# Three gathered tiles in four chunks fetched row by row through SyncE and ScalarE, in place of one in two

**Profile.** One profiled execution on the slowest core, in us unless ns is written; L12 is line 12 of the kernel. 1 busy time (PEld: TensorE's weight loads), 2 busy tenths in 40 slices (PEclk: granted clock), 3 DMA queues, 4 the chain that ended last, 5 costly groups with the idle time before them and its releaser, 6 DMA issues.

```text
span 3887.5 us, 71399 instructions
## 1 busy us (share of the span) xinstructions
PE 3174.8 (82%) x15646; PEld 2155.2 (55%) x15646; DVE 2668.5 (69%) x6635; ACT 1317.0 (34%) x2373; POOL 2900.8 (75%) x3088
## 2 busy tenths in 40 slices
PE   7888888888887878788888887888788888887887
PEld 6555555555555555555555555555555555555554
DVE  5777667666667667667666667667667666667666
ACT  4333333333333333333333333333333333333332
POOL 6777777777777777777777777777777777777775
PEclk9999888898888898888898888898888898888888
DMA  8222222222222222222222222222222222222221
GB/s 245 59 60 61 61 61 64 64 64 66 65 66 65 62 66 65 66 65 65 64 64 66 65 66 65 62 65 65 65 65 65 64 64 65 65 66 65 62 68 53
DMA packets 264842, 265.93 MB, mean 68 GB/s; under 512 B 117907, under 2 KB 215302, under 8 KB 264438
## 3 DMA queue, kind: packets, MB, share of 16 engines
q0 software_dynamic: 98272, 201.46, 20.2%
q1 hardware_dynamic: 151652, 55.20, 5.6%
q10 hardware_dynamic: 14642, 6.85, 0.6%
HBM read 241.41 MB, written 28.21 MB: 69 GB/s over the span
## 4 chain that ended last, share of the span: by engine, by line
POOL 69%; issue 24%; PE 3%; SPq 1%; DMA 1%; DVE 1%; POOLq 0%; ACT 0%; ACTq 0%; DVEq 0%
POOL rows L670 69%; SPq L407 1%; PE win_ps L826 1%; DMA x_ring<-in_x 1%; PE w_ps L717 1%; PE hid_ps L781 0%; PE w_ps L804 0%; PE hid_ps L785 0%; SPq L403 0%; PE hid_ps L708 0%; PE row_ps L741 0%; PE w_ps L800 0%; POOLq L332 0%; POOLq L658 0%; POOLq L660 0%
## 5 line engine op out<-in xcount | busy, mean ns | idle before, releaser
L670 POOL DMA_INDIRECT rows<-projected,idx x2905 | 2741.1, 944 | 891.1 <-issue 885.7
L1029 ACT ACTIVATE h<-hid_ps,bias 128x448 f32<-128x448 f32 x896 | 566.8, 633 | 1338.7 <-PE hid_ps L785 922.3
L804 PE MATMUL w_ps<-w_diag,h 128*128 128x256 f32 x3136 | 936.9, 423 | 0.0
L826 PE MATMUL win_ps<-msg,one_hot 128*64 128x256 f32 x6250 | 800.1, 388 | 0.0
L781 PE MATMUL hid_ps<-emb,w_groups 128*128 128x224 f32 x1792 | 555.1, 483 | 298.4 <-DVE emb L1261 293.9
L1331 DVE TENSOR_TENSOR dot<-rows,own_ps 128x1344 f32<-128x1344 f32 (+1 forms) x227 | 346.3, 1525 | 580.7 <-DMA rows<-projected,idx 580.6
L804 PEld LDWEIGHTS w_ps<-w_diag,h 128*128 128x128 f32 x3136 | 656.1, 216 | 146.5 <-issue 34.3
L781 PEld LDWEIGHTS hid_ps<-emb,w_groups 128*128 128x128 f32 x1792 | 468.1, 270 | 396.6 <-issue 313.9
L800 PE MATMUL w_ps<-b_rows,ones_bf 128*128 128x512 bf16 (+1 forms) x896 | 352.8, 394 | 379.6 <-DVE msg L1352 369.5
L826 PEld LDWEIGHTS win_ps<-msg,one_hot 128*64 128x64 f32 x6250 | 400.5, 136 | 472.6 <-issue 326.3
L1343 DVE TENSOR_TENSOR msg<-w_ps,rows 128x256 f32<-128x256 f32 (+1 forms) x896 | 343.6, 383 | 201.2 <-PE w_ps L804 200.8
(11 more groups left out here) (151 smaller groups left out, 2380.0 us busy)
## 6 DMA issues: line engine op xcount, KB each, us to landing
stage<-projected SPq DMA_DIRECT2D x6048, 0.5 KB
rows<-projected,idx POOLq DMA_INDIRECT x2905, 2.5
stage<-projected ACTq DMA_DIRECT2D x864, 0.5 KB
old_sum<-node_sum SPq DMA_DIRECT2D x112, 64.0 KB
node_sum<-new_sum SPq DMA_DIRECT2D x112, 64.0 KB
node_sum<-in_x SPq DMA_DIRECT2D x1, 6250.0 KB, 24.0
x_ring<-in_x ACTq DMA_DIRECT2D x24, 256.0 KB, 4.8
projected<-proj SPq DMA_DIRECT2D x24, 256.0 KB, 4.8
```

Of the source, the lines that this page charges most:

```text
L670: pool.indirect_dma_start(rows[b][h][:, v - h * HALF_V, :], None, rows_of[:, :], bass.IndirectOffsetOnAxis(ap=column[:, v:v + 1], axis=0))\
L804: last = nc.tensor.matmul(bank[:, 2 * P * j:2 * P * (j + 1)], h2[b][:, t * P:(t + 1) * P], w2_diag[:, :], start=False, stop=j == len(pairs ...
L826: last = nc.tensor.matmul(win_ps[s * WINDOW:(s + 1) * WINDOW, 0:MSG], one_hot[b][:, v, :], msg[h][:, v - h * HALF_V, 0:MSG], start=v < 2, ...
L1029: nc.scalar.activation(to[:, i * HCOL:(i + 1) * HCOL], hid_ps[n % 2][:, 0:HCOL], ACT.Silu, bias=bias01[:, layer:layer + 1]).then_inc(hid_c ...
```

**Old kernel.**

- time, median of 3: 3891.0 us
- time of the profiled execution: 3889.39 us
- span of the profiled execution: 3887.5 us
- PE busy: 3174.8 us (82%)
- DVE busy: 2668.5 us (69%)
- ACT busy: 1317.0 us (34%)
- POOL busy: 2900.8 us (75%)
- mean granted TensorE clock: 0.891
- chain that ended last: POOL 69%, issue 24%, PE 3%

**Task.**

```python
xs = s @ W_up0 / 32 ** 0.5                 # s, v: scalar and vector part of x
xv = einsum('nmc,mk->nkc', v, W_up1) / 32 ** 0.5
h = silu(emb(r) @ mlp_w0 + mlp_b0); h = silu(h @ mlp_w1 + mlp_b1)
w = (h @ mlp_w2 + mlp_b2).reshape(-1, 4, 32)
ss, vv = xs[senders], xv[senders]          # the gather: one row of 512 B for each edge
m0, m3 = w[:, 0] * ss, w[:, 3] * (vv . Y1) / SQ3
m1, m2 = w[:, 1] * ss * Y1, w[:, 2] * vv
msg = segment_sum([m0, m3, m1, m2], receivers)
out = layernorm(x + (msg @ W_out) / 16)
```

**Change tried.** Loops go over four chunks instead of two. In a group of four chunks, the last tile of chunks 1, 2 and 3 comes through one of three stages, with an offset list and a semaphore each. SyncE fetches stages 0 and 1, 64 rows in each chunk; ScalarE fetches stage 2, 32 rows in each chunk. Over the kernel 26 groups of four have three staged tiles each, 78 tiles, where 54 pairs had one each. The first 8 chunks instead of 6 take their indices from `idx_first`, and the register load of the window's node has no bounds check any more.

```diff
--- before.py
+++ after.py
@@ -33,13 +33,13 @@
 NODE_GROUPS = NODE_TILES // NG
 SHORT = NODE_TILES - NODE_GROUPS * NG
 RING = 4
-SP_ROWS = 112
-ACT_ROWS = P - SP_ROWS
 ROW_BYTES = 4 * FEAT
-SHARING = CHUNKS // 2 - 2
+QUAD = 4
+STAGES = QUAD - 1
+SHARING = CHUNKS // QUAD - 2
 RAW = ((0, 0), (0, 1), (1, 0))
 RAW_GROUPS = 4
-FIRST = 6
+FIRST = 2 * QUAD
 FRONT = 3
 
 
@@ -49,7 +49,7 @@
 
 
 LAST_PARTS = (((0, 8, 1), (8, HALF_V, 2)), ((0, 8, 2), (8, 12, 2), (12, HALF_V, 2)))
-assert 2 * LAST_B <= 8 and CHUNKS % 2 == 0 and NODE_GROUPS % RING == 0 and LAG % 2 == 0
+assert 2 * LAST_B <= 8 and CHUNKS % QUAD == 0 and NODE_GROUPS % RING == 0 and LAG % QUAD == 0
 
 
 def spread(ap, axis, n):
@@ -146,10 +146,10 @@
         left_col = [sb(f"left_col{b}", [P, V], I32) for b in range(2)]
         window_off = [sb(f"window_off{b}", [P, 1]) for b in range(2)]
         idx = [sb(f"idx{b}", [P, V], I32) for b in range(2)]
-        sender_list = sb("sender_list", [1, P], I32)
-        offset_list = sb("offset_list", [1, P], I32)
+        sender_list = sb("sender_list", [1, STAGES, P], I32)
+        offset_list = [sb(f"offset_list{i}", [1, P], I32) for i in range(STAGES)]
         window_node = sb("window_node", [1, CHUNKS], I32)
-        stage = sb("stage", [P, FEAT])
+        stage = [sb(f"stage{i}", [P, FEAT]) for i in range(STAGES)]
         one_hot = [sb(f"one_hot{b}", [P, V, WINDOW]) for b in range(2)]
         square = sb("square", [P, 3, V])
         norm2 = sb("norm2", [P, V])
@@ -254,8 +254,7 @@
         nodes_loaded = sem("nodes_loaded")
         senders_loaded = sem("senders_loaded")
         offsets_ready = sem("offsets_ready")
-        sp_gathered = sem("sp_gathered")
-        act_gathered = sem("act_gathered")
+        fetched = [sem(f"fetched{i}") for i in range(STAGES)]
         staged = sem("staged")
         turn_open = sem("turn_open")
         cast_ready = sem("cast_ready")
@@ -322,18 +321,23 @@
 
 
 
+            def one(c, norms):
+                body(c // 2, c % 2, c, norms, c // QUAD, c % QUAD)
+
+            def four(q, norms):
+                for j in range(QUAD):
+                    body(2 * q + j // 2, j % 2, None, norms, q, j)
+
             for c in range(FIRST):
-                body(c // 2, c % 2, c, False)
-            with eng.Fori(FIRST // 2, LAG // 2) as k:
-                body(k, 0, None, False)
-                body(k, 1, None, False)
-            for c in range(LAG, LAG + 2):
-                body(c // 2, c % 2, c, True)
-            with eng.Fori(LAG // 2 + 1, CHUNKS // 2 - 2) as k:
-                body(k, 0, None, True)
-                body(k, 1, None, True)
-            for c in range(CHUNKS - 4, CHUNKS):
-                body(c // 2, c % 2, c, True)
+                one(c, False)
+            with eng.Fori(FIRST // QUAD, LAG // QUAD) as q:
+                four(q, False)
+            for c in range(LAG, LAG + QUAD):
+                one(c, True)
+            with eng.Fori(LAG // QUAD + 1, CHUNKS // QUAD - 2) as q:
+                four(q, True)
+            for c in range(CHUNKS - 2 * QUAD, CHUNKS):
+                one(c, True)
 
         def after(k, b, steps=1):
 
@@ -385,38 +389,48 @@
 
         table_bytes = table.rearrange("n f -> (n f)").bitcast(U8)
 
-        def in_stage(at):
-
-            return at is None or 1 <= at // 2 <= SHARING
-
-        def stages_next(at):
-
-            return at is None or at // 2 + 1 <= SHARING
-
-        def by_pool(k, b, h):
-
-            return 16 * (HALF_V - 1) * k + 16 if b == 1 and h == 1 else 16 * HALF_V * k
-
-        def fetch_rows(eng, engine, signal, first, end):
-
-            for j in range(first, end, 16):
+        def in_stage(at, j):
+
+            return j > 0 and (at is None or 1 <= at // QUAD <= SHARING)
+
+        def fills(at, ahead=1):
+
+            return at is None or 1 <= at // QUAD + ahead <= SHARING
+
+        def by_pool(k, at, q, j, h):
+
+            if h == 0:
+                return 16 * HALF_V * k
+            if at is not None:
+                return 16 * sum(HALF_V - in_stage(c, c % QUAD) for c in range(j % 2, at, 2))
+            return 16 * (((2 * HALF_V - 2) * q + 2 if j % 2 else (2 * HALF_V - 1) * q + 1) + (HALF_V - j % 2) * (j // 2))
+
+        def fetch_rows(eng, engine, i, first, end):
+
+            for r in range(first, end, 16):
                 _, offsets = nc.values_load_multi_w_load_instructions(
-                    offset_list[0:1, j:j + 16], engines=[engine], min_val=0, max_val=(NODES - 1) * ROW_BYTES,
+                    offset_list[i][0:1, r:r + 16], engines=[engine], min_val=0, max_val=(NODES - 1) * ROW_BYTES,
                     skip_runtime_bounds_check_because="an edge's sender is a node")
-                for i, offset in enumerate(offsets):
-                    eng.dma_start(stage[j + i:j + i + 1, :].bitcast(U8),
+                for n, offset in enumerate(offsets):
+                    eng.dma_start(stage[i][r + n:r + n + 1, :].bitcast(U8),
                                   table_bytes[bass.ds(offset, ROW_BYTES)].rearrange("(a f) -> a f", a=1))\
-                       .then_inc(signal, 16)
+                       .then_inc(fetched[i], 16)
 
         @block.sync
         def _(sp):
-            def fetch(first, end):
-                fetch_rows(sp, mybir.EngineType.SP, sp_gathered, first, end)
-
-            def load_senders(k):
-
-                sp.dma_start(sender_list[0:1, :], src2[bass.ds((2 * k + 1) * V + V - 1, 1), :])\
-                  .then_inc(senders_loaded, 16)
+            def fetch(at, j, part):
+
+                i, half, ahead = ((1, 1, 0), (0, 0, 1), (0, 1, 1), (1, 0, 1))[j]
+                if fills(at, ahead):
+                    fetch_rows(sp, mybir.EngineType.SP, i, 64 * half + part.start, 64 * half + part.stop)
+
+            def load_senders(q):
+
+                first = ((QUAD * q + 1) * V + V - 1) * P
+                each = src[bass.ds(first, 2 * CHUNK + P)]
+                for i in range(STAGES):
+                    sp.dma_start(sender_list[0:1, i, :], each[i * CHUNK:i * CHUNK + P].rearrange("(a n) -> a n", a=1))\
+                      .then_inc(senders_loaded, 16)
 
             def load_rows(k, b, at):
                 c = 2 * k + b
@@ -512,7 +526,8 @@
             def windows(c, n):
 
                 _, nodes = nc.values_load_multi_w_load_instructions(
-                    window_node[0:1, bass.ds(c, n)], engines=[mybir.EngineType.SP], min_val=0, max_val=NODES - 1)
+                    window_node[0:1, bass.ds(c, n)], engines=[mybir.EngineType.SP], min_val=0, max_val=NODES - 1,
+                    skip_runtime_bounds_check_because="an edge's receiver is a node")
                 return [node_sum[bass.ds(node, P), :] for node in nodes]
 
             def save_window(c, window):
@@ -523,39 +538,33 @@
                 sp.wait_ge(turn_ln[4], turn + 1)
                 sp.dma_start(out[bass.ds(turn * P, P), :], ln_out[half][:, :]).then_inc(ln_saved[half], 16)
 
-            def chunk(k, b, at, norms):
+            def chunk(k, b, at, norms, q, j):
                 c = 2 * k + b
                 if norms and has_next(at):
                     sp.dma_start(ln_in[b][:, :], node_sum[bass.ds((c - LAG) * P, P), :]).then_inc(ln_loaded[b], 16)
-                if b == 0 and stages_next(at):
-                    load_senders(k + 1)
+                if j == 0 and fills(at):
+                    load_senders(q + 1)
                 sp.wait_ge(left_ready, c + 1)
+                sp.sem_inc(turn_open, 1)
                 n = T + LAST_B if at == CHUNKS - 1 else V
                 sp.dma_start(leftover[:, bass.ds(c * V, n)], left_col[b][:, 0:n]).then_inc(left_saved[b], 16)
-                if b == 1 and stages_next(at):
-                    fetch(48, 80)
+                if j in (1, 3) and fills(at):
+                    sp.wait_ge(offsets_ready, STAGES * q + (j + 1) // 2)
+                    sp.sem_inc(turn_open, 1)
+                fetch(at, j, slice(0, 16))
                 if norms and from_chunk(at, LAG + 1) and has_next(at):
                     save_turn(c - LAG - 1, 1 - b)
-                if stages_next(at):
-                    if b == 0:
-                        sp.wait_ge(offsets_ready, k + 1)
-                        sp.sem_inc(turn_open, 1)
-                        fetch(0, 32)
-                    else:
-                        fetch(80, SP_ROWS)
+                fetch(at, j, slice(16, 32))
                 if has_next(at, 3):
                     load_rows(*after(k, b, 3), None if at is None else at + 3)
+                fetch(at, j, slice(32, 64))
                 if from_chunk(at, 1):
                     before, window = windows(c - 1, 2)
                     save_window(c - 1, before)
-                    if b == 0 and stages_next(at):
-                        fetch(32, 48)
                     sp.wait_ge(window_saved, 16 * c)
                 else:
                     window, = windows(0, 1)
                     sp.wait_ge(sums_started, 32)
```

(62 more changed lines are left out.)

**Effect.** Change in run time: +8.1%.

The kernel after takes 4208.67 us (median of four, 4199.03 to 4214.09) beside 3890.75 us before: a ratio of 1.0812, 95% interval 1.0799 to 1.0825. It is slower by 318 us. The profiled execution took 4214.09 us, its span is 4212.3 us.

A forecast was written before the change was run, and what follows sets the result against it. ScalarE was taken to bound the kernel at 38.3 us a chunk: 104 x (38.3 - 34.3) = 416 us more, some 4307 us in all. A little off for a chain that shrinks more gave 4270 us, from 4120 to 4430.

The forecast's parts named there:

- GpSimd sets the pace before: GpSimd's row gathering, 1.25 us a tile, about 34.3 us a chunk before and 33.9 after, with the other engines waiting.
- 24 fewer tiles for GpSimd: GpSimd's gathering: 78 tiles staged instead of 54, so it loses 24 tiles of 1.25 us, 30 us.
- ScalarE's stretch from the end of a chunk's last silu to the deviation: ScalarE between chunks: copies, offsets, 32 row issues and a table load, estimated at 15.8 us.
- The 32 issues: ScalarE's row issuing in each chunk: 5.45 us for 16 rows, about 1.8 for the next offsets, 5.45 again.
- The copies and offsets ahead: ScalarE's work between the last silu and its row issues: 1.8 us.
- The chain ahead of that stretch: ScalarE from a chunk's deviation to its last silu: 25.2 us, able to shrink by up to 2.7 us.
- VectorE's wait ahead of `one_hot` for `win_ps`: VectorE's wait inside a chunk, 2.7 us, which would be gone because win_ps would be done by then.
- ScalarE's chunk is the two together: ScalarE's whole chunk: 25.2 - 2.7 + 15.8 = 38.3 us, above GpSimd's 33.9; 416 us over 104 chunks.
- a chain that closes up further: ScalarE's chain inside a chunk shrinks by more than 2.7 us; a little was taken off for it.
- SyncE is left with almost no slack: SyncE's issuing: 64 rows a chunk take 24 us, and other issues leave almost no slack in 34 us.
- ScalarE keeps up after all: ScalarE's chain inside a chunk closes to under 19 us, GpSimd keeps the pace, 3861 us; faster was given 0.06.

**Why the prediction was right, and where it missed.**

The main cause of the measured outcome is ScalarE: 32 row DMAs in each chunk occupy its in-order stream for 12.4 us, so that its chunk grows to 37.5 us, and GpSimd, which set the pace at 34.3, waits for it by way of the indices that VectorE makes. With ScalarE's single rows cut from 32 to 16 a chunk, and one DMA of 16 neighbouring rows in place of the others, the kernel took 3905 us instead of 4209; with SyncE's cut from 64 to 32 in the same way instead, it took 4209.3, no change.

Point by point:

- **GpSimd sets the pace before, 34.3 us a chunk, and 33.9 with the tiles taken off it.** Right: 34.3 us, measured over 80 chunks, and 34.1 with both issuers' single rows halved. The sums are a little off: 27.5 and 27.25 tiles of 1.25 us are 34.4 and 34.1.
- **24 fewer tiles for GpSimd are worth 24 x 1.25 = 30 us.** Right as a quantity, and hidden in the result. With both issuers' single rows halved the kernel took 3862.5 us, 0.92% under the kernel before on that chip, with an interval of 0.76 to 1.09%; 30 us are 0.77%.
- **ScalarE's stretch from the end of a chunk's last silu to the deviation of the layer norm that opens its next chunk: 15.8 us.** Close: in one chunk of the profile after it is 2050.25 - 2035.50 = 14.75 us. The 32 issues took 12.43 us where 12.7 was worked out. The copies and offsets ahead took 0.9 us instead of 1.8, as the list that ScalarE reads in this chunk had been written long before. The mean from 800 to 3700 us is 15.3, because of something that the sum put at nothing: in every fourth chunk, where the loop returns, 2.7 to 2.9 us pass between the last issue and the table load, and 0.1 in the others. That is 0.7 us a chunk.
- **The chain ahead of that stretch, from the deviation to the last silu, shrinks from 25.2 us by at most 2.7.** Mis-sized, on the small side: it went to 2035.50 - 2013.62 = 21.9 us, 3.3 less (on the mean from 800 to 3700 us from 25.9 to 22.2). VectorE's wait ahead of `one_hot` for `win_ps` fell from 299.5 us to 14.2 as forecast, and with it ScalarE's first wait for `hid_ps`, from 2.40 to 0.97 us. But ScalarE's waits for VectorE's small results ahead of the silus (0.87 for `r_clip` to none, 1.08 to 0.31 for `norm`) closed as well.
- **ScalarE's chunk is the two together, 38.3 us, and 104 chunks at 4.0 us more make 416 us.** The term was mis-sized by 0.8 us: 37.5 us. It is a mean of unequal chunks: 36.6, 36.8, 37.8 and then 39.2 for the one with the loop's return in it. 104 x (37.5 - 34.3) = 333 us; measured 318. That the two lie so close is in part luck: the first twenty chunks lose 80 us, 4 us each, and some 13 us come back at the end. The prediction took some off the sum for a chain that closes up further and gave 4270, 61 us too much, inside its range.
- **SyncE is left with almost no slack.** Right, and more so than the prediction used. For the case that ScalarE keeps up after all, the prediction gave the pace back to GpSimd, at 3861 us, and that step was wrong: with ScalarE's issues taken out altogether, and only the two stages of SyncE left, the kernel still took 3931 us, and with ScalarE at 16 rows 3905. SyncE's four chunks take 140 to 141 us there against GpSimd's 136 to 138, so the pace would have stopped at SyncE's 35.0 us a chunk. Only with SyncE's single rows halved too did it go back to GpSimd, and the time to 3862.5 us.

The Trainium skill, page "Perfetto Trace Analysis", section "What "DMA-bound" means", says that a kernel can be bound by an issuing engine whose sequencer track is solid with DMA slices. The trace comes near it for SyncE in the kernel with 16 single rows on ScalarE: its slices fill 25.8 of 33.5 us, with no pause over 1.5 us. For ScalarE it does not take a solid track: in the kernel after its row slices fill 12.4 of 37.5 us, and it sets the pace because its other work has to wait behind them. The same page, section "DMA Optimizations", says that balancing DMAs across the engines that can issue them may help where issuing is the bottleneck. Here it did not: the kernel in which ScalarE issues a third of the single rows is 278 us slower than the one in which it issues none and GpSimd gathers those tiles.

**What to carry to other kernels.**

An engine at 34% busy time is not two thirds free: before giving it DMAs to issue, read in its timeline how long one pass of its in-order stream is from its first result to its last (25.2 us here), add the issues (0.39 us a row with its register loads), and compare the sum with the pace: with 32 rows it is 37.6 us against GpSimd's 34.3, with 16 rows 31.4. It is an estimate, as waits inside the pass close up and a table load or a loop's return is added. Look then at the next issuer in the same way, since taking the first limit away leads straight to the second: three limits lay here within 10%, ScalarE with 32 rows at 37.5, SyncE with 64 at 35.0 and GpSimd at 34.1 us a chunk.

**What the runs showed of the hardware.**

A longer wait of TensorE brings a slower start. The chunk before and the chunk after, in stretches (from:to, length, busy us of PE, PEld, DVE, ACT and POOL with instructions, granted clock, DMA share, GB/s). Before:

```profile
2038.00:2040.00 2.00, 0.26 (x4) 0.00 (x0) 1.60 (x1) 1.97 (x4) 1.51 (x2) 1.00 0.22 58
2040.00:2042.00 2.00, 1.06 (x3) 0.99 (x4) 1.93 (x11) 0.26 (x1) 1.39 (x3) 0.79 0.17 43
2042.00:2044.00 2.00, 2.00 (x7) 1.79 (x7) 2.00 (x4) 0.63 (x1) 1.70 (x2) 0.50 0.26 67
2044.00:2046.00 2.00, 2.00 (x12) 1.93 (x11) 2.00 (x3) 1.31 (x3) 1.39 (x3) 0.86 0.20 52
```

After:

```profile
2045.00:2049.00 4.00, 0.00 (x0) 0.00 (x0) 0.00 (x0) 0.05 (x1) 3.01 (x4) 0.88 0.20 52
2049.00:2053.00 4.00, 0.00 (x0) 0.00 (x0) 2.31 (x3) 3.65 (x7) 2.85 (x4) 0.50 0.18 51
2053.00:2055.00 2.00, 1.16 (x3) 1.09 (x4) 1.61 (x10) 1.75 (x3) 1.70 (x2) 0.50 0.40 101
2055.00:2057.00 2.00, 2.00 (x7) 1.78 (x7) 2.00 (x4) 0.63 (x1) 1.39 (x3) 0.50 0.41 103
2057.00:2059.00 2.00, 2.00 (x9) 1.89 (x8) 2.00 (x3) 1.03 (x2) 1.61 (x2) 0.67 0.25 67
```

After 9.5 us without a matmul the first ones run at a granted clock of 0.50, the level of 1.2 GHz, and the sixteen matmuls into `hid_ps` take 530 ns each on the mean over the kernel, where they took 483: 16 x 47 = 0.75 us a chunk, in the chain that had become the longest. Not every group is slower: the 28 matmuls a chunk into `w_ps` with `w_diag` take 379 ns where they took 423. The mean granted clock fell from 0.891 to 0.873 although TensorE is busy for less of the time (71% instead of 82%). The Trainium skill, page "TensorE: Matmul & The Clock Gate", section "What's actually happening", names the two levels and puts the lower one down to an idle array; the stretches above agree.

ScalarE's table load takes 1.28 us, before and after, and the deviation starts 0.02 us behind it. The Trainium skill, page "ScalarE: Activation LUTs", section "What ACT_TABLE_LOAD costs", puts a switch at 2.66 us with a drain of 1.38 us. The load agrees with the 1.28 us that are left of that. For the drain the measurement differs: none shows between the load at 2048.95 and the activation at 2050.25, nor ahead of the load, which starts 0.11 us behind the last issue.
